# A masked-attention kernel: tile 0's x half gathered from x, pairs 5 to 7 packed a step later, and the third and fourth group's jobs and packs one step further in front

## The diff under test

- The x half of tile 0's neighbour rows is gathered from the input `x` as soon as the indices of group 0 exist, without the wait for the table. The value half is gathered from the table's right half by indices 2i + 1 (`idx_v`, one more operation on VectorE). Tile 0 so has six gathers of half a row instead of three of a whole one; TensorE waits for the first three ahead of tile 0's transposes and for the others ahead of its sum.
- Pair 5 is packed in the loop at n = -1, no more before it, and pairs 6 and 7 at n = 0 and 1 instead of -1 and 0. Pair 5 is loaded after the x half of tile 0 has landed. The third adjacency buffer is used by pair 2 alone, so the gathers of tiles 2 and 3 wait for three packs, no more for six.
- Pairs 8 to 11 are packed at n = 4 to 7 (were 5 to 8), pairs 12 to 15 at 12 to 15 (were 13 to 16), and the four jobs of groups 2 and 3 begin at n = 8 and 16 (were 9 and 17). Four of the eight loads of pairs inside the loop are issued a step earlier.

```diff
--- before.py
+++ after.py
@@ -50,7 +50,7 @@
 RINGS = 4
 LAST = 2
 GUESS = 0x5F3759DF
-SPLIT = 0
+SPLIT = 1
 ROWS = 8
 
 ALONE = 20
@@ -93,6 +93,7 @@
         p_self = [sb(f"p_self{i}", [P, 1]) for i in range(2)]
         mask_list = [sb(f"mask_list{i}", [P, G, LISTED], F16) for i in range(2)]
         idx_all = sb("idx_all", [P, TILES, LC], U32)
+        idx_v = sb("idx_v", [P, SPLIT, LC], U32)
         negm_all = sb("negm_all", [P, TILES, 1])
         bad_all = sb("bad_all", [P, NG, 3])
 
@@ -199,12 +200,12 @@
 
         def adj_slot(p):
 
-            home = [0, 1, 2, 0, 1, 2] + [q % 2 for q in range(6, PAIRS)]
+            home = [0, 1, 2] + [(q + 1) % 2 for q in range(3, PAIRS)]
             return home[p], home[:p].count(home[p])
 
         def adj_earlier(p):
 
-            home = [0, 1, 2, 0, 1, 2] + [q % 2 for q in range(6, PAIRS)]
+            home = [0, 1, 2] + [(q + 1) % 2 for q in range(3, PAIRS)]
             same = [q for q in range(p) if home[q] == home[p]]
             return same[-1] if same else None
 
@@ -276,12 +277,13 @@
 
             sp.wait_ge(s("v_out"), 16 * HALVES)
             load_pair(4)
-            load_pair(5)
             for t in range(3):
                 own_in(t)
+
+            sp.wait_ge(s("gathx0"), 16 * LC)
+            load_pair(5)
             for t in range(3, 6):
                 masked_in(t)
-
             sp.wait_ge(s("gath0"), 16 * LC)
             load_pair(6)
             load_pair(7)
@@ -302,8 +304,8 @@
                         sp.dma_start(diag[0:P - 1, TILES - 1 - ALONE:TILES - ALONE],
                                      flat[last:N * N - 1].rearrange("(p m) -> p m", m=row)[:, 0:1]).then_inc(s("diag"), 16)
                     sp.dma_start(diag[P - 1:P, TILES - 1 - ALONE:TILES - ALONE], adj[N - 1:N, N - 1:N]).then_inc(s("diag"), 16)
-                if n in (1, 2, 6, 7, 8, 9, 14, 15):
-                    load_pair({1: 8, 2: 9, 6: 10, 7: 11, 8: 12, 9: 13, 14: 14, 15: 15}[n])
+                if n in (1, 2, 5, 6, 8, 9, 13, 14):
+                    load_pair({1: 8, 2: 9, 5: 10, 6: 11, 8: 12, 9: 13, 13: 14, 14: 15}[n])
                 if tile(n - 1):
                     t = n - 1
                     if t == TILES - 2:
@@ -367,13 +369,25 @@
                 pool.wait_ge(s("pw"), 3 * t + 2)
                 g_.tensor_scalar(shift[b][:, :], ysum[b][:, :], rstd[b][:, :], -1.0 / D, ALU.mult, ALU.mult).then_inc(s("pw"), 1)
 
+            def gather_half(t, h):
+
+                pool.sem_inc(s("passed_p"), 1)
+                for c in range(LC):
+                    into = vals01[:, t, c, h * D:(h + 1) * D] if c < 2 else vals2[0:FILL[c], t, h * D:(h + 1) * D]
+                    index = idx_v if h else idx_all
+                    g_.indirect_dma_start(out=into, out_offset=None, in_=table_halves if h else x,
+                                          in_offset=bass.IndirectOffsetOnAxis(ap=index[0:FILL[c], t, c:c + 1], axis=0),
+                                          bounds_check=(2 * N if h else N) - 1).then_inc(s(f"gath{t}" if h else f"gathx{t}"), 16)
+
             pool.wait_ge(s("idx"), 1)
             pool.wait_ge(s("vals0"), 1)
+            gather_half(0, 0)
+            pool.wait_ge(s("idx_v"), 1)
             pool.wait_ge(s("table_x"), 64)
             pool.wait_ge(s("v_out"), 16 * HALVES)
-            gather(0)
+            gather_half(0, 1)
             gather(1)
-            pool.wait_ge(s("or1"), 6)
+            pool.wait_ge(s("or1"), 3)
             for t in range(2, RINGS):
                 gather(t)
             for n in range(TILES + 1):
@@ -652,6 +666,9 @@
                 k += 1
                 dve.wait_ge(s("decode"), base + k)
                 v_.tensor_scalar(idx_all[:, bass.ts(g, G), :].rearrange("p t c -> p (t c)"), keyg[:, :], float(N - 1), None, ALU.min).then_inc(s("idx"), 1)
+                if g == 0:
+                    dve.wait_ge(s("idx"), 1)
+                    v_.tensor_scalar(idx_v[:, :, :], idx_all[:, 0:SPLIT, :], 2.0, 1.0, ALU.mult, ALU.add).then_inc(s("idx_v"), 1)
                 assert k == STEPS_OF_GROUP
 
             def scores(t):
@@ -744,9 +761,8 @@
             masks(0)
             select(0)
             pack(4)
-            pack(5)
-
-            PACKS = {-1: 6, 0: 7, 5: 8, 6: 9, 7: 10, 8: 11, 13: 12, 14: 13, 15: 14, 16: 15}
+
+            PACKS = {-1: 5, 0: 6, 1: 7, 4: 8, 5: 9, 6: 10, 7: 11, 12: 12, 13: 13, 14: 14, 15: 15}
             for n in range(-1, TILES + 1):
                 if tile(n - 1):
                     epilogue(n - 1)
@@ -761,14 +777,14 @@
                 if n == ALONE - 5:
                     dve.wait_ge(s("diag"), 48)
                     v_.tensor_scalar(self_bias[:, :], diag[:, :], -UNLISTED, UNLISTED, ALU.mult, ALU.add).then_inc(s("self_bias"), 1)
-                if n in (1, 9, 17):
-                    decode(1 + n // 8)
-                elif n in (2, 10, 18):
-                    compact(1 + n // 8)
-                elif n in (3, 11, 19):
-                    masks(1 + n // 8)
-                elif n in (4, 12, 20):
-                    select(1 + n // 8)
+                if n in (1, 8, 16):
+                    decode({1: 1, 8: 2, 16: 3}[n])
+                elif n in (2, 9, 17):
+                    compact({2: 1, 9: 2, 17: 3}[n])
+                elif n in (3, 10, 18):
+                    masks({3: 1, 10: 2, 18: 3}[n])
+                elif n in (4, 11, 19):
+                    select({4: 1, 11: 2, 19: 3}[n])
 
             v_.reduce_max(verdict[:, 0:1], bad_all[:, :, :].rearrange("p g e -> p (g e)"), axis=AX.X).then_inc(s("verdict"), 1)
             dve.wait_ge(s("negm"), TILES)
@@ -922,14 +938,16 @@
                 if tile(n + 3) and n + 3 >= 1:
                     masked_transposed(n + 3)
 
-                if n in (3, 11, 19):
-                    starts(1 + n // 8)
-                elif n in (4, 12, 20):
-                    slots(1 + n // 8)
+                if n in (3, 10, 18):
+                    starts({3: 1, 10: 2, 18: 3}[n])
+                elif n in (4, 11, 19):
+                    slots({4: 1, 11: 2, 19: 3}[n])
 
                 if tile(n):
                     r = n % RINGS
                     pe.wait_ge(s("PT"), n + 1)
+                    if n < SPLIT:
+                        pe.wait_ge(s(f"gath{n}"), 16 * LC)
                     if n:
                         pe.wait_ge(s("acc"), n)
                     if n < ALONE:
@@ -941,7 +959,10 @@
 
                 if tile(n + 2):
                     t, r = n + 2, (n + 2) % RINGS
-                    pe.wait_ge(s(f"gath{r}"), 16 * LC * (t // RINGS) + 16 * LC)
+                    if t < SPLIT:
+                        pe.wait_ge(s(f"gathx{t}"), 16 * LC)
+                    else:
+                        pe.wait_ge(s(f"gath{r}"), 16 * LC * (t // RINGS) + 16 * LC)
                     if t == 0:
                         pe.wait_ge(s("prodc"), 2 + RINGS)
                     for h in range(H):
```

## The computation

```python
lQ = masked_x @ Wlq;  lK = x @ Wlk;  lV = x @ Wlv + blv
gQ = masked_x @ Wgq;  gK = mean(x) @ Wgk;  gV = mean(x) @ Wgv + bgv
es = masked_x @ Wes;  eV = masked_x @ Wev + bev
local  = where(adj, lQ @ lK.T / 16, -1e9)          # 4096 x 4096, nearly all masked
glob   = gQ @ gK.T / 16
m      = max(rowmax(local), glob, es)
le, ge, ee = exp(local - m), exp(glob - m), exp(es - m)
res    = (le @ lV + ge * gV + ee * eV) / (sum(le) + ge + ee)
out    = layernorm(x + maximum(res, masked_x))
```

## Where the time went without the edit

| what | value |
|---|---|
| time, median of 3 runs | 290.38 us (288.84 to 290.7) |
| the profiled execution's own time | 288.7 us |
| its span | 287.0 us |
| PE busy | 258.4 us, 90% of the span |
| DVE busy | 200.2 us, 70% |
| ACT busy | 171.5 us, 60% |
| POOL busy | 158.4 us, 55% |
| granted TensorE clock, mean | 0.967 |
| granted TensorE clock, 60 to 80 us | 0.74 |
| PE busy, 60 to 80 us | 13.78 of 20 us |

### Profiler output for the unedited kernel

How to read it: one execution, slowest core, us unless ns; L and a number is a source line. 1 busy time by engine, 2 the same in 40 slices (tenths; PEclk the granted TensorE clock), 3 DMA queues, 4 the chain that set the end, 5 groups by cost and what they waited for, 6 DMA issues and landing times. The chain is left out here.

```text
span 287.0 us, 5620 instructions
## 1 busy us (share of the span) xinstructions
PE 258.4 (90%) x1592; PEld 223.3 (78%) x1592; DVE 200.2 (70%) x710; ACT 171.5 (60%) x480; POOL 158.4 (55%) x207
## 2 busy tenths in 40 slices
PE   2889998927999999998999999899999999999960
PEld 2778887717888888777888888787888888888840
DVE  0464966156899776869998769889887566446675
ACT  2546543342567755675686655767775776888641
POOL 7000000076467657877776478886764787878310
PEclk9999999766999999999999999999999999999996
DMA  7999999999948954598897546975543676555111
GB/s 235 394 364 403 375 316 376 282 390 315 322 121 287 328 160 131 147 275 298 276 297 214 144 129 179 320 236 167 180 151 111 167 218 184 152 158 183 64 37 37
DMA packets 44150, 65.45 MB, mean 228 GB/s; under 512 B 8533, under 2 KB 34904, under 8 KB 44120
## 3 DMA queue, kind: packets, MB, share of 16 engines
q1 hardware_dynamic: 32840, 39.66, 42.2%
q0 software_dynamic: 6656, 20.98, 24.7%
q10 hardware_dynamic: 4624, 4.46, 4.5%
HBM read 56.69 MB, written 12.58 MB: 241 GB/s over the span
## 5 line engine op out<-in xcount | busy, mean ns | idle before, releaser
L355 POOL DMA_INDIRECT vals<-table,idx_all x96 | 108.0, 1125 | 96.0 <-issue 80.5
L939 PE MATMUL bank<-vals,PT 128*128 128x256 f32 x192 | 46.9, 380 | 0.6 <-ACT PT L480 0.6
L664 DVE CUSTOM_DVE_ANT_0 SE<-bank,bias 128x448 f32<-128x448 f32 x32 | 19.9, 622 | 35.9 <-issue 34.6
L919 PE MATMUL bank<-xTl,TT 128*128 128x320 f32 x128 | 40.3, 437 | 2.2 <-ACT xTl L521 2.2
L939 PEld LDWEIGHTS bank<-vals,PT 128*128 128x128 f32 x192 | 35.7, 190 | 5.5 <-ACT PT L480 0.8
L513 ACT ACTIVATE o_t<-y,shift,rstd 128x256 f32<-128x256 f32 x31 | 18.6, 599 | 35.0 <-POOL shift L368 32.6
L828 PE MATMUL bank<-mT,A 128*128 128x128 f32 x256 | 34.8, 280 | 0.6 <-ACT mT L412 0.6
L965 PE MATMUL bank<-wevx,mT 128*128 128x259 f32 x128 | 33.8, 387 | 0.0
L952 PE MATMUL bank<-ident,vals 128*128 128x128 f32 x192 | 26.9, 278 | 6.7 <-DMA vals<-table,idx_all 6.7
L828 PEld LDWEIGHTS bank<-mT,A 128*128 128x128 f32 x256 | 32.0, 196 | 0.8 <-ACT gKT L458 0.8
L952 PEld LDWEIGHTS bank<-ident,vals 128*128 128x128 f32 x192 | 23.3, 143 | 10.0 <-DMA vals<-table,idx_all 7.0
(11 more groups left out here) (143 smaller groups left out, 460.7 us busy)
## 6 DMA issues: line engine op xcount, KB each, us to landing
adj_area<-in_adj SPq DMA_DIRECT2D x14, 1024.0 KB, 8.1
table<-held ACTq DMA_DIRECT2D x16, 256.0 KB, 6.8
m_row<-in_L_gnn_masked_x SPq DMA_DIRECT2D x32, 128.0 KB, 4.2
table<-in_x SPq DMA_DIRECT2D x4, 1024.0 KB, 13.6
x_own<-in_x SPq DMA_DIRECT2D x32, 128.0 KB, 4.1
out_rows<-o_t SPq DMA_DIRECT2D x32, 128.0 KB, 1.8
held<-in_x SPq DMA_DIRECT2D x2, 1024.0 KB, 10.3
vals<-in_adj SPq DMA_DIRECT2D x2, 1024.0 KB, 12.5
```

The source lines that it names most:

```text
L355: g_.indirect_dma_start(out=into, out_offset=None, in_=table, in_offset=bass.IndirectOffsetOnAxis(ap=idx_all[0:FILL[c], t, c:c + 1], axis= ...
L664: v_.tensor_tensor_reduce(out=Et[:, 0:KEYS], in0=bank[2][:, 0:KEYS], in1=bias[t % 3][:, 0:KEYS], scale=1.0, scalar=3.0e38, op0=ALU.add, op ...
L919: last = t_.matmul(bank[2][:, P:KEYS], TT[t % 3][:, h * P:(h + 1) * P], xTl[t % 2][:, h, :], start=(h == 0), stop=(h == H - 1))
L939: last = t_.matmul(bank[4][:, 0:D], PT[n % 2][:, c + 1, :], v, start=(n >= ALONE and c == 0), stop=(c == LC - 1))
```

## A guess before measuring

It took TensorE's wait for tile 0's gather as the bound where the change acts: 3.5 us gained, minus about 1 lost to VectorE, plus about 0.7 from groups 2 and 3, gives 3.2 us; forecast 287.2 us, range 284.0 to 290.6.

## Measured

Slower: a run takes 2.2% more time than it did.

The changed kernel takes 297.01 us (median, 294.13 to 298.36) against 290.54 us for the kernel before: a ratio of 1.0215, 95% interval 1.0164 to 1.0266. It is slower, by 1.6 to 2.7%.

The account below looks back on a forecast made before the run.

Parts of the forecast that it names:

- lead at the start: Before the main loop: x-half gathers from about 51.5 us shorten TensorE's 6.74 us wait for tile 0's rows; 3.5 us gained.
- groups 2 and 3 being ready sooner: Later loop steps: jobs and packs of groups 2 and 3 a step earlier gain about 0.7 us.
- second term: First loop steps: VectorE's extra packs take back about 1 us, mostly paid by tile 6's 2.62 us slack and earlier start.
- strongest way to be wrong: Step 1: pile-up delays scores of tiles 3 to 6 beyond the lead, unrecovered, about 292 us; slower by over 1%: 0.11.

## Afterwards

### Why the prediction was wrong

It forecast 287.2 us and a faster kernel; the changed kernel takes 297.01 us and is 2% slower.

**The main cause.** At step n = 1 of the main loop, VectorE has to do the pack of pair 7 (which reduces the adjacency of two tiles to codes) and then the decode of group 1 (the first job of the next eight tiles' lists) between two scores. Pack, decode, epilogue and score make 10.8 us of work in a step for which TensorE takes about 6. VectorE works in program order, so the epilogue of tile 1, whose sums TensorE had finished at 85.4 us, begins only at 93.2 us, 7.8 us later, behind both. The Trainium skill, PSUM — Partial Sum Buffer, section Engine vs sequencer instructions, says that VectorE's queue is strictly first in, first out, and the trace agrees with these 7.8 us. Until that epilogue has read its bank, TensorE cannot write the next tile's sum: it stands still for 3.85 us. Moving this one pack from n = 0 to n = 1 in the kernel before, and nothing else, raised it from 290.37 to 295.43 us; moving pairs 5 to 7 alone gave 296.57 against 290.29 us, with the same 10.82 us between the two scores as in the changed kernel (6.07 before). Putting packs 5 and 6 both at n = -1 in the changed kernel, so that pack 7 stands at n = 0, brought the two scores to 6.08 us apart and the time from 297.01 down to 292.72 us.

**The step that failed.** The prediction's sum was 3.5 us of lead at the start, minus about 1 us lost to VectorE, plus about 0.7 us from groups 2 and 3 being ready sooner. The step that failed is the second term, that VectorE would take back about 1 us. The prediction had about the right figures, 10.5 us of work against a TensorE step of 6.5, and then set it against slack that lay elsewhere: the earlier start, of which 0.29 us was left at tile 2's score, and the 2.62 us for which tile 6's score had waited, several steps later. Such slack cannot be spent backwards. The difference, over 4 us, stands in step 1 at once: from tile 2's score to tile 3's the lead of 0.29 us became a lag of 4.46. TensorE, busy for 20.00 of the 20 us from 100 to 120, did not catch up, and tile 31's score is 8.17 us late. The term was some 6 us rather than 1: 4.75 us between the scores of tiles 2 and 3 and another 1.39 between those of 3 and 4. The prediction had named this very pile-up as the strongest way to be wrong, but priced it at about 292 us; moving pairs 5 to 7 alone gave 296.57.

**The lead at the start** was put at 3.5 us, and only its first part is right. Tile 0's transposes did come 5.2 us sooner. Tile 1's gathered rows were expected at 69 to 70 us, which against transposes that had run at 72.39 leaves 2.4 to 3.4 us and not the 3 to 4 that was stated; they came at 70.86. With the wait of 3.89 us ahead of them and a granted clock of 0.63 behind it, tile 1's score was only 0.30 us ahead. With the split gather alone those rows came at 68.32, tile 1's score was 2.38 us ahead, and the kernel took 288.56 against 290.29 us. The prediction did not see that the moved loads of adjacency would stand in the same stretch as tile 1's gather: its three gathers took 6.6 to 7.4 us to land beside loads issued at 61.04 and 63.17, and 4.6 to 5.8 with the split gather alone, where the loads came at 65.98. That the loads are the reason was argued from this, not shown.

**Why pair 5's pack seemed free to move.** Before the change it ran from 64.9 to 69.2 us, and VectorE then still idled for 3.30 us ahead of tile 0's score. With pairs 5 to 7 packed a step later and nothing else changed, VectorE idled there for 9.13 us, and that score came no sooner (72.47 against 72.52 us). Nothing was gained where the pack had been, and packs 6 and 7 slid one step towards the decode. Beside the split gather the move did help that one score: it was 5.59 us sooner in the changed kernel, and 4.23 with the split gather alone, where it followed the pack at once. The wait for tile 1's rows used that up.

**Groups 2 and 3 a step earlier** were credited with 0.7 us, for which no sum was given, and gave nothing: alone 290.51 against 290.37 us. The steps with packs 8 to 11 were put at over 7 us each; in the kernel before, the scores around them are 7.12, 7.12, 8.27 and 6.65 us apart, so this holds for three of the four. In the changed kernel the rest of the loss stands beside the move, 297.01 against 294.89 us without it. These two were not timed side by side and their intervals overlap, so whether it costs anything on top of the late packs stays open; in the profiles, the scores fall back by 2.9 us from tile 4 to tile 8 with it and not at all without it, and 0.5 of that is regained by the end. TensorE's waits for an epilogue between 100 and 150 us came to 2.9 us with it, 1.4 without it and 1.1 in the kernel before.

**The sum as measured:** the split gather about -1.7 us (288.56 less 290.29), the later packs +6.3 (296.57 less 290.29), both together +4.6 (294.89 less 290.29), and groups 2 and 3 some +2 more.

### What to carry to other kernels

In a pipeline with jobs at fixed steps, add up each engine's work step by step, in program order, and compare the worst step with the step of the engine that bounds the loop. A mean busy share (VectorE's is 68 to 70% here) and slack in other steps say nothing about a step with 10.8 us of work in a period of 6. Before a job is moved out of a stretch where another engine waits anyway, look whether it cost anything there: here VectorE still idled 3.30 us behind it, and the step that it pushed its successors into had no room.

### What the runs showed of the hardware

A gather of half rows cost GpSimd as much issue time as one of whole rows: in the changed kernel the three issues of tile 0's x half took 1.30, 1.02 and 0.96 us and those of its value half 1.02, 1.01 and 0.95 us, with rows of 1 KB, and tile 0's three whole-row issues in the kernel before 1.30, 1.02 and 0.96 us with rows of 2 KB. Splitting this gather by columns therefore about doubled GpSimd's time for it.

TensorE's clock fell after one wait and not after a somewhat shorter one. In the changed kernel, behind the standstill of 3.85 us, the granted clock was 0.68 from 93.8 to 97 us and 0.77 from 97 to 100 us, so in part at the lower of its two levels (1.2 of 2.4 GHz), and the next six sums took 2.18 us instead of 1.46. With pairs 5 to 7 moved alone the wait was 4.09 us and the clock 0.53 from 94 to 97 us. With pack 7 alone moved, the wait was 2.72 us, and the clock stayed at 1.00. The length of one wait does not decide it alone: with the split gather alone TensorE waited 2.32 us for tile 0's rows, after a stretch in which it was busy for 1.40 of 2 us (58 to 60), and the clock was 0.73 from 64 to 68 us. The Trainium skill, TensorE: Matmul & The Clock Gate, section Part 1: The HAM clock gate (the "warmup" mystery), says that the throttled state is the default and that activity releases it; the changed kernel agrees with that, as its clock was back at 1.00 from 100 to 103 us, with TensorE at work since 93.86. So a wait can cost more than its own length: behind it the scores of tiles 3 and 4 were 7.43 us apart in the changed kernel, against 6.03 with the pile-up of step 1 removed and 5.77 behind the shorter wait, at full clock.
